# A decoder layer on one core: second scores by query halves, projections in their own PSUM bank, head loads in three parts

## The chip, the cores and the metric

The program runs on one core of a Trainium2 chip. The metric is the device time of one execution in microseconds (us). Before the change it is 1734.54 us, the median of three runs (1734.32 to 1734.67).

## The reference

One decoder layer on x of shape (4, 1024, 256), float32: self attention with 16 heads of 16 features, an added term that all heads share (a rotary part of 32 features), and a causal mask; then attention over a context of 77 rows; then a mixture of 8 experts, two per token; a residual and a layer norm close each of the three. The change touches only the self attention:

```python
c_kv = x @ W_kv_down                                   # 128 columns
k_rope = _rotary_apply(c_kv @ W_k_rope, cos, sin)      # 32 columns, one for all heads
k = (c_kv @ W_k_up).reshape(Bb, Tt, NH, HD)            # 16 heads of 16
v = (c_kv @ W_v_up).reshape(Bb, Tt, NH, HD)
q = (x @ W_q).reshape(Bb, Tt, NH, HD)
q_rope = _rotary_apply(x @ W_q_rope, cos, sin)
scores = jnp.einsum('bqhd,bkhd->bhqk', q, k)
scores = scores + jnp.einsum('bqr,bkr->bqk', q_rope, k_rope)[:, None]
scores = jnp.where(causal[None, None], -jnp.inf, scores / scale)
w = jax.nn.softmax(scores, axis=-1)
attn = jnp.einsum('bhqk,bkhd->bqhd', w, v).reshape(Bb, Tt, D_MODEL)
```

## The kernel before

**Periods.** The self attention goes through 16 periods G: batch row b = G // 4, and in it the group g = G % 4 of four heads. The exact softmax needs each query's maximum first, so scores are computed twice. The *first scores* (L791, 24 units per group, `S1_UNITS`) have queries on the partitions; VectorE (DVE) takes each row's maximum (L1304). The maxima are turned (L798), negated (L1312) and put as one more row into the query matrix `qs` by a DMA (`place_maxima`, L636). The *second scores* (L863 and L864, 48 units per period) have keys on the partitions; ScalarE (ACT) takes the exponential out of PSUM (L1137); POOL zeroes later keys in the diagonal blocks (L484); the *value products* (L879) accumulate from it, two steps at a time, and ACT copies their sums out (`copy_out`, L1120).

**Order on TensorE (PE).** All engines work their lists in order; the lists are written out by Python. In period G, PE runs the 48 units of second scores of group G: 12 steps (j, c) of four heads, j being the block of 128 keys and c the half of 512 queries, in the order (0,0) (0,1) (1,0) (1,1) (2,0) (2,1) (3,0) (3,1) (4,1) (5,1) (6,1) (7,1). Behind chosen units it runs an item of *side work*, at places that `side_of` sets from the costs in `COST` and `unit_cost`: the first scores of group G+1 from unit 1 to 36, the turn of the maxima last of these, and in the first three periods of a batch row four *projections* each for the next row (x turned, c, q, k, r for the rotary parts, v; two halves of 512 tokens). Four units of first scores of group G+2 follow behind units 43 to 46 (`AHEAD`).

**PSUM.** There are eight banks of 512 columns. Second scores alternate between banks 4 and 5; value products hold banks 6 and 7, one per query half; side work, first scores and projections alike, alternates between two slots of two banks (0 and 1, 2 and 3). `take_slot` makes PE wait until the item before in its slot has been read.

**A projection's way out.** For x, c, q, k ("split"): ACT copies the high part out of PSUM (`side_high`, queued behind the exponential of the next unit), DVE subtracts it to get the low part (`side_low`, queued behind the next maxima), and only that frees the slot. For r: two products and a sum on DVE (L1287, L1292), a copy on ACT (L1114), a subtraction on POOL (L472). For v: a copy on ACT (L1108). The parts of q and k go to DRAM (`save_parts`).

**Head loads.** SyncE's queue (SP) loads the group's rows of q and k from DRAM (L590) and, for g < 2, copies of the rotary rows from `rs` (L612), into one of two sets, by halves of 512 positions; `load_klow` loads k's low parts (L601). In period G, half 0 of group G+2 goes out behind unit 32 (`FREED`), half 1 behind unit 48. First scores of a group need half 0 from unit 0 of `S1_UNITS` and half 1 from unit 8 (`SECOND`); both waits stand in `s1_unit`.

Of the kernel before, what the change touches and what calls it, by code (L numbers as in the profile page):

```python
# [49 lines left out]
S2_STEPS = [(j, c) for j in range(NT) for c in range(2) if c == 1 or j < NT // 2]  # L50
# [3 lines left out]
FREED = 8 * HG  # L54
LAST_C0 = S2_STEPS.index((3, 0))
# [7 lines left out]
AHEAD_AT = 43  # L63


def unit_cost(n):
    i, hs = S1_UNITS[n]
    return len(hs) * (0.3 + 0.133 * (i + 1))


def side_of(G):

    b, g = divmod(G, NG)
    main = []
    if G + 1 < NGB:
        units = [("s", G + 1, n) for n in range(AHEAD, N_S1)]
        extra = [(name[0], b + 1, int(name[1])) for name in PROJ_IN[g]] if b + 1 < B else []
        gap = len(units) // (len(extra) + 1)
        for m, unit in enumerate(units):
            main.append(unit)  # L80
            if m % gap == gap - 1 and m // gap < len(extra):
                main.append(extra[m // gap])
        main.append(("t", G + 1, 0))
    costs = [unit_cost(it[2]) if it[0] == "s" else COST[it[0]] for it in main]
    placed, so_far = [], 0.0
    for it, cost in zip(main, costs):
        placed.append((BEGIN + int((END - BEGIN) * so_far / sum(costs)), it))
        so_far += cost
    if G + 2 < NGB:
        placed += [(AHEAD_AT + n, ("s", G + 2, n)) for n in range(AHEAD)]  # L90
    return placed


FIRST_ITEMS = [(name[0], 0, int(name[1])) for name in PROJ_FIRST]
# [14 lines left out]
SLOT = [m % 3 if m < N_FIRST else (m - N_FIRST) % 2 for m in range(len(ITEMS))]  # L109
BEFORE_IN_SLOT = [max([k for k in range(m) if SLOT[k] == SLOT[m]], default=None) for m in range(len(ITEMS))]  # L110
SPLITS = [m for m, it in enumerate(ITEMS) if KIND[it[0]] == "split"]
# [16 lines left out]
SAVE_AT = [[(k, it) for k, it in placed if it[0] in "qk"] for placed in SIDE]  # L128
# [14 lines left out]
def layer(nc, x, ctxT, mask, w_all, kwT, qw, vwT, qb, kb, vb, wrT, w1, w3, w2, ident, causal, before,  # L143
          numbers, filling, rope, out):
    ctx = ExitStack()
    with ctx:
# [140 lines left out]
        with nc.Block() as block:  # L287
# [41 lines left out]
            def _(dve):  # L329
                dve.memset(ps[:, 6:8, :], 0.0).then_inc(s_wl, 1)  # L330
# [88 lines left out]
        def item(kind, b, h):  # L419
            return ORDINAL[PLACE[(kind, b, h)]]  # L420

        def made(kind, b, h):

            return sum(KIND[it[0]] != "max" for it in ITEMS[:PLACE[(kind, b, h)] + 1])
# [28 lines left out]
        with nc.Block() as block:  # L453
            @block.gpsimd
            def _(pool):
# [9 lines left out]
                def rope_low(b, h):  # L465
                    pool.wait_ge(s_rh, item("r", b, h))
# [5 lines left out]
                    pool.tensor_tensor(rs[:, :, 1, cols], rt[:, 0, :, :], rs[:, :, 0, cols].bitcast(F32),  # L472
# [15 lines left out]
                for h in range(2):  # L488
                    rope_low(0, h)
                for G in range(NGB):  # L490
                    for u in range(N_PV):
                        for n in range((G * N_PV + u) * HG, (G * N_PV + u + 1) * HG):
                            for _, b, h in ROPE_AT.get(n - 4, ()):
                                rope_low(b, h)
# [83 lines left out]
            def _(sp):  # L578
                def load_heads(G, h):
# [3 lines left out]
                    if g == 0:  # L583
                        for s in s_stg:
                            sp.wait_ge(s, b * 64 + 32 * (h + 1))
                        sp.wait_ge(s_rs, b * 2 + h + 1)
                    for scr, dst, parts in ((scr_q, qs, (0, 1)), (scr_k, kas, (0, 0))):
                        for r, part in enumerate(parts):
                            src = scr[b:b + 1, part, g * HG * HD:(g + 1) * HG * HD, cols]
# [1062 lines left out]
```

## Time and profile before

| | us |
|---|---|
| median of three runs | 1734.54 |
| profiled execution | 1734.5 |
| its span, first to last instruction | 1732.4 |
| start-up, to the first second scores | 99.9 |
| 16 periods of self attention | 873.3 |
| context attention and routing, to about 1213 | 239.8 |
| experts and output | 519.4 |

Over the span PE is busy 1391.6 us (80%), DVE 804.1 (46%), ACT 651.2 (38%), POOL 393.9 (23%). A matmul's end is modelled, so a busy PE is not PE at its peak. The granted clock of TensorE is a share of 2.4 GHz: 1.00 is that, 0.50 is 1.2 GHz.

### The profile page before, as it was taken

How to read it: one execution, taken by the hardware profiler on the slowest of the kernel's cores; microseconds unless marked ns; L12 is line 12 of the kernel's file. 1: busy time of each engine (PE TensorE's matmuls, PEld its weight loads, DVE VectorE, ACT ScalarE, POOL GpSimd, SP SyncE). 2: the span in 40 equal slices, each digit the busy share in tenths (PEclk: the TensorE clock that was granted, in tenths of full speed). 3: DMA queues.
4: the chain of work that ended last, by engine and by line, in shares of the span. 5: the costliest groups of instructions: out<-in, count | busy, mean ns of one | idle time of the engine just before them, and what ended most of it. 6: DMA issues, size and time to landing. Idle time of an engine off the chain costs nothing.

```text
span 1732.4 us, 22349 instructions
## 1 busy us (share of the span) xinstructions
PE 1391.6 (80%) x6940; PEld 981.7 (57%) x6941; DVE 804.1 (46%) x2066; ACT 651.2 (38%) x1283; POOL 393.9 (23%) x567
## 2 busy tenths in 40 slices
PE   4788888889988888898999357665518999999990
PEld 3455555555554555555554147554416888888880
DVE  3564454445454355554652157845472333333335
ACT  2124445434444344354555213222243333333333
POOL 2101111102121011011111144454461222222224
PEclk9678899879989789998999766566558999999995
DMA  5924125621434441256320254320151111111118
GB/s 173 188 55 99 32 79 98 129 72 31 86 80 88 90 98 19 79 98 123 49 50 25 73 156 121 112 94 25 52 186 53 49 49 52 52 49 49 52 40 294
DMA packets 96316, 147.11 MB, mean 85 GB/s; under 512 B 15504, under 2 KB 50320, under 8 KB 96080
## 3 DMA queue, kind: packets, MB, share of 16 engines
q1 hardware_dynamic: 83632, 120.71, 29.6%
q0 software_dynamic: 6864, 20.01, 3.3%
q10 hardware_dynamic: 5744, 5.43, 1.0%
q8 instruction: 42, 0.69, 0.2%
q14 instruction: 34, 0.28, 0.1%
HBM read 77.62 MB, written 49.36 MB: 73 GB/s over the span
## 4 chain that ended last, share of the span: by engine, by line
PE 62%; DVE 14%; DMA 6%; POOL 5%; ACT 4%; issue 4%; SPq 3%; ACTq 0%; DVEq 0%; POOLq 0%
PE ps L1075 12%; PE ps L879 9%; PE ps L791 9%; PE ps L863 9%; PE ps L1062 7%; PE ps L864 6%; PE ps L758 4%; DMA kas<-kbs_rs 4%; DVE ps L1304 4%; DVE den L1364 3%; POOL xs L535 2%; ACT pT L1137 2%; PE ps L1083 2%; SPq L612 1%; PE ps L1045 1%
## 5 line engine op out<-in xcount | busy, mean ns | idle before, releaser
L1304 DVE CUSTOM_DVE_ANT_0 ps<-ps,tri_w 128x896 f32<-128x896 f32 (+7 forms) x512 | 379.9, 781 | 384.1 <-PE ps L791 382.5
L1137 ACT ACTIVATE pT<-ps 128x512 f32<-128x512 f32 (+3 forms) x768 | 361.8, 491 | 501.5 <-PE ps L864 497.1
L863 PE MATMUL ps<-qs,kas 97*128 97x512 f32 (+2 forms) x768 | 315.9, 414 | 26.0 <-ACT pT L1137 24.0
L791 PE MATMUL ps<-kas,qs 96*128 96x512 f32 (+2 forms) x768 | 244.7, 405 | 67.1 <-DMA kas<-kbs_rs 21.5
L484 POOL TENSOR_SCALAR_AFFINE_SELECT pT<-pT 128x256 f32<-128x256 f32 x256 | 109.7, 428 | 763.2 <-ACT pT L1137 763.1
L864 PE MATMUL ps<-qs,kbs_rs 96*128 96x512 f32 (+2 forms) x768 | 279.5, 365 | 0.0
L863 PEld LDWEIGHTS ps<-qs,kas 97*128 97x128 f32 x768 | 152.4, 198 | 195.0 <-ACT pT L1137 96.5
L791 PEld LDWEIGHTS ps<-kas,qs 96*128 96x128 f32 x768 | 147.0, 215 | 118.1 <-DVE nmax L1304 27.9
L879 PE MATMUL ps<-pT,vaug 128*17 128x512 f32 (+3 forms) x1536 | 171.9, 572 | 0.3 <-POOL pT L484 0.3
L864 PEld LDWEIGHTS ps<-qs,kbs_rs 96*128 96x128 f32 x768 | 155.1, 202 | 6.6
L1062 PE MATMUL ps<-w2s,hidT 128*128 x576 | 136.1, 379 | 0.8 <-ACT hidT L1247 0.8
L1075 PE MATMUL ps<-w13h,xbh 128*128 x288 | 120.7, 419 | 0.1
L1062 PEld LDWEIGHTS ps<-w2s,hidT 128*128 128x128 f32 x576 | 109.1, 190 | 18.6 <-issue 1.0
L1247 ACT ACTIVATE hidT<-ps 128x512 f32<-128x512 f32 x72 | 43.2, 599 | 189.5 <-PE ps L1083 189.5
L1075 PE MATMUL ps<-w13h,xbl 128*128 x288 | 114.1, 396 | 0.0
L1075 PE MATMUL ps<-w13l,xbh 128*128 x288 | 114.0, 396 | 0.0
L1557 DVE TENSOR_TENSOR hid<-ps,sil 128x512 f32<-128x512 f32 x72 | 49.8, 692 | 135.9 <-PE ps L1075 135.9
L1364 DVE RECIPROCAL den<-den 128x1024 f32<-128x1024 f32 x8 | 52.4, 6553 | 70.4 <-DMA den<-scr_o 70.4
L879 PEld LDWEIGHTS ps<-pT,vaug 128*17 128x17 f32 x1536 | 38.0, 105 | 73.5 <-issue 51.7
L459 POOL TENSOR_TENSOR mark<-nhalf 128x1 f32<-128x1 f32 x76 | 14.3, 188 | 284.0 <-DVE yb L1567 272.7
L564 POOL DMA_INDIRECT sums<-yb,ib x72 | 71.1, 987 | 33.2 <-issue 32.4
L1304 DVE DVE_READ_ACCUMULATOR2_ANT nmax<- 128x1 f32 x512 | 72.4, 141 | 0.1
(184 smaller groups left out, 1744.2 us busy)
## 6 DMA issues: line engine op xcount, KB each, us to landing
xb<-xs SPq DMA_DIRECT2D x72, 129.0 KB, 2.1
scr_q<-stg SPq DMA_DIRECT2D x16, 512.0 KB, 2.9
scr_k<-stg SPq DMA_DIRECT2D x16, 512.0 KB, 4.7
qs<-scr_q SPq DMA_DIRECT2D x64, 128.0 KB, 3.5
kas<-scr_k SPq DMA_DIRECT2D x64, 128.0 KB, 4.4
qs<-kbs_rs SPq DMA_DIRECT2D x32, 256.0 KB, 5.6
kas<-kbs_rs SPq DMA_DIRECT2D x32, 256.0 KB, 6.7
kbs_rs<-scr_k SPq DMA_DIRECT2D x64, 128.0 KB, 5.5
```

The source lines that it names most:

```text
L484: pool.affine_select(pT[:, U % DEEP_P, h:h + 2, 0:P], pT[:, U % DEEP_P, h:h + 2, 0:P], pattern=[[0, 2], [1, P]], compare_op=ALU.is_ge, fil ...
L564: pool.indirect_dma_start(out=sums[:, :], out_offset=bass.IndirectOffsetOnAxis(ib[:, d, :], 0), in_=yb[:, d, :], in_offset=None).then_inc( ...
L758: ins = pe.matmul(outp, a, w, start=first and n == 0, stop=n == len(terms) - 1)
L791: ins = pe.matmul(ps[:, slot + bank, 0:n_k], qs[0:KROWS, G % 2, h, i * P:(i + 1) * P], kas[0:KROWS, G % 2, h, k0:k0 + n_k], start=True, st ...
L863: pe.matmul(o, kas[:, G % 2, h, j * P:(j + 1) * P], qs[:, G % 2, h, w0:q1], start=True, stop=False)
L864: pe.matmul(o, kbs[:, h, j * P:(j + 1) * P], qs[0:KROWS, G % 2, h, w0:q1], start=False, stop=True).then_inc(s_s2, 1)
L879: ins = pe.matmul(ps[h * 32:h * 32 + HD + 1, 6 + c, q0 - c * HALF:HALF], vaug[:, b % 2, j, g * HG + h, :], pT[:, U % DEEP_P, h, 0:q1 - q0] ...
L1062: ins = pe.matmul(ps[:, 7, 0:D], hidT[:, p, c, :], wide(w2s, e, c), start=c == 0, stop=c == F // P - 1)
L1075: ins = pe.matmul(ps[:, bank + p, :], a[:, p, c, :], wide(w, e, part, c), start=k == 0, stop=k == len(terms) - 1)
L1137: act.activation(pT[:, U % DEEP_P, h, 0:q1 - q0], ps[:, 4 + n % 2, q0 - w0:q1 - w0], ACT.Exp, scale=ATT_SCALE).then_inc(s_exp, 1)
L1304: ins = dve.tensor_tensor_reduce(own_scores, own_scores, tri_w[:, T - n_k:T], 1.0, CAUSAL, ALU.add, ALU.max, col)
L1364: dve.reciprocal(den[:, H % 2, :, :], den[:, H % 2, :, :]).then_inc(s_rec, 1)
```

## The change

The order of the second scores becomes (0,0) to (3,0), then (0,1) to (7,1): the first query half is done after 16 units, and its keys after 32. The value products of both halves use bank 6; `copy_out` runs twice a period, 512 columns each, behind units 20 (half 0) and 4 of the next period (half 1). Projections are cut into items of one bank (o = 0, 1; c has one), all in bank 7, spread evenly over the units by count; `v1` moves to the fourth period. First scores keep the two slots of two banks for themselves; their places are now set by unit numbers (units 1 to 11 for the first four, 12 to 40 for the other 16, the turn at 41). During start-up the projections go round six single banks. SP loads q half 0 behind unit 16, k half 0 behind unit 32, and half 1 behind unit 48 as before. ACT's rotary copy comes 6 units behind its item in place of 9, POOL's subtraction 3 units behind that in place of 4.

```diff
-S2_STEPS = [(j, c) for j in range(NT) for c in range(2) if c == 1 or j < NT // 2]
+S2_STEPS = [(j, 0) for j in range(NT // 2)] + [(j, 1) for j in range(NT)]
-FREED = 8 * HG
+Q_FREED = NT // 2 * HG
+K_FREED = NT * HG
-PROJ_IN = (("x0", "c0", "q0", "k0"), ("r0", "v0", "x1", "c1"), ("q1", "k1", "r1", "v1"), ())
+PROJ_IN = (("x0", "c0", "q0", "k0"), ("r0", "v0", "x1", "c1"), ("q1", "k1", "r1"), ("v1",))
-COST = {"x": 2.6, "q": 2.6, "k": 2.6, "c": 1.6, "r": 2.6, "v": 1.6, "t": 0.8}
-BEGIN, END = 1, 37
+FIRST_AT, SECOND_AT, TURN_AT, AHEAD_AT = 1, 12, 41, 43
+N_RING = 6
+def units_of(name, b):
+    return [(name[0], b, int(name[1]), o) for o in range(1 if name[0] == "c" else 2)]
 def side_of(G):
...
+        for n in range(AHEAD, SECOND):
+            placed.append((FIRST_AT + (n - AHEAD) * (SECOND_AT - FIRST_AT) // (SECOND - AHEAD), ("s", G + 1, n)))
+        for n in range(SECOND, N_S1):
+            placed.append((SECOND_AT + (n - SECOND) * (TURN_AT - SECOND_AT) // (N_S1 - SECOND), ("s", G + 1, n)))
+        placed.append((TURN_AT, ("t", G + 1, 0)))
+        if b + 1 < B:
+            extra = [it for name in PROJ_IN[g] for it in units_of(name, b + 1)]
+            placed += [(2 + m * (TURN_AT - 5) // len(extra), it) for m, it in enumerate(extra)]
...
-SLOT = [m % 3 if m < N_FIRST else (m - N_FIRST) % 2 for m in range(len(ITEMS))]
+def bank_of(m):
+    if m < N_FIRST:
+        return m % N_RING
+    return (ORDINAL[m] - 1) % 2 * 2 if KIND[ITEMS[m][0]] == "max" else 7
...
-                rope_at.setdefault(n + 9, []).append(it)
+                rope_at.setdefault(n + 6, []).append(it)
...
 def scores_period(G):
...
-                    sp.wait_ge(s_s2, G * N_S2 + FREED)
-                    if G + 2 < NGB:
-                        load_heads(G + 2, 0)
+                    saves(G, 0, Q_FREED - 4)
+                    sp.wait_ge(s_s2, G * N_S2 + Q_FREED)
+                    if G + 2 < NGB:
+                        load_heads(G + 2, 0, 0)
+                    saves(G, Q_FREED - 4, K_FREED - 4)
+                    sp.wait_ge(s_s2, G * N_S2 + K_FREED)
+                    if G + 2 < NGB:
+                        load_heads(G + 2, 0, 1)
                     if G + 1 < NGB:
                         load_klow(G + 1, 0)
+                    saves(G, K_FREED - 4, N_S2)
...
 def pv_step(U):
-                    if u == 0 and G > 0:
-                        pe.wait_ge(s_oT, G)
+                    if j == 0 and U > 0:
+                        pe.wait_ge(s_oT, 2 * G + c)
...
-                        ins = pe.matmul(ps[h * 32:h * 32 + HD + 1, 6 + c, q0 - c * HALF:HALF],
+                        ins = pe.matmul(ps[h * 32:h * 32 + HD + 1, 6, q0 - c * HALF:HALF],
...
-                def copy_out(G):
-                    act.wait_ge(s_pv, (G + 1) * N_PV)
+                def copy_out(G, c):
+                    act.wait_ge(s_pv, G * N_PV + (LAST_C0 + 1 if c == 0 else N_PV))
...
+                            if u == 1 and h == 0 and G >= 1:
+                                copy_out(G - 1, 1)
+                            if u == LAST_C0 + 2 and h == 0:
+                                copy_out(G, 0)
-                        if u == 0 and G >= 1:
-                            copy_out(G - 1)
```

## Rows read from the trace of the kernel before

**Rows 1.** The page, part 4: the chain that ended last, by line.

```profile
...
PE ps L1075 12%; PE ps L879 9%; PE ps L791 9%; PE ps L863 9%; PE ps L1062 7%; PE ps L864 6%; PE ps L758 4%; DMA kas<-kbs_rs 4%; DVE ps L1304 4%; DVE den L1364 3%; POOL xs L535 2%; ACT pT L1137 2%; PE ps L1083 2%; SPq L612 1%; PE ps L1045 1%
...
```

**Rows 2.** Windows: stretch, length, busy by engine (PE, PEld, DVE, ACT, POOL), clock, DMA.

```profile
...
99.90:933.30 833.40, 743.39 (x3910) 456.69 (x3909) 417.32 (x1009) 380.81 (x770) 116.89 (x245) 0.90 0.35 74
...
```

**Rows 3.** Waits of PE, periods 0 to 14: us in total, times, longest.

```profile
...
PE ps L791 <- DMA kas<-kbs_rs: 21.5, 10, 4.4
PE ps L863 <- ACT pT L1137: 20.0, 67, 0.9
PE ps L791 <- DVE stg L1278: 14.5, 12, 1.6
PE ps L791 <- DVE xTl L1272: 9.4, 6, 1.7
PE ps L791 <- DVE ckl L1275: 8.2, 6, 1.4
PE ps L791 <- DVE nmax L1304: 5.4, 6, 1.6
PE ps L798 <- DVE nmax L1304: 4.6, 6, 0.8
PE ps L791 <- DVE rt L1287: 1.9, 6, 0.4
PE ps L791 <- ACT vaug L1108: 1.8, 6, 0.4
```

**Rows 4.** Timeline, period 9: start, length, what, [idle before <- releaser].

```profile
...
673.78 0.39 PE L758 MATMUL ps<-xTl,wh 128*128 128x512 f32 x1
...
675.18 0.59 ACT L1099 ACTIVATE ckh<-ps 128x512 fp32r<-128x512 f32 x1
...
676.76 0.69 DVE L1275 TENSOR_TENSOR ckl<-ps,ckh 128x512 fp32r<-128x512 f32 x1
...
677.50 0.74 PE L791 MATMUL ps<-kas,qs 96*128 96x512 f32 x2 [1.44 <-DVE ckl L1275]
...
```

**Rows 5.** Windows: behind that wait, and at the end of period 13.

```profile
...
678.10:681.50 3.40, 3.40 (x10) 2.63 (x9) 1.95 (x3) 1.20 (x2) 0.41 (x1) 0.50 1.09 135
...
886.30:889.70 3.40, 3.40 (x19) 0.69 (x18) 0.61 (x4) 0.53 (x2) 0.49 (x2) 0.51 0.02 5
...
```

**Rows 6.** Windows: single periods 1, 5, 8, 13 and 15.

```profile
...
162.20:219.20 57.00, 51.41 (x278) 31.78 (x277) 30.26 (x71) 26.59 (x53) 9.58 (x17) 0.91 0.25 47
397.50:453.00 55.50, 49.91 (x279) 31.46 (x278) 30.40 (x73) 26.58 (x53) 9.59 (x17) 0.94 0.26 48
567.90:636.40 68.50, 58.88 (x275) 36.61 (x274) 28.96 (x72) 26.44 (x53) 6.53 (x16) 0.80 0.39 93
...
848.40:891.80 43.40, 41.90 (x243) 25.07 (x242) 24.51 (x66) 23.65 (x49) 6.54 (x16) 0.96 0.30 50
...
933.30:973.20 39.90, 34.60 (x208) 17.16 (x208) 0.00 (x0) 23.71 (x51) 6.95 (x17) 1.00 0.07 21
...
```

**Rows 7.** Lines by form, period 9: busy us, mean ns of one.

```profile
...
L1272 DVE TENSOR_TENSOR xTl<-ps,xTh 128x1024 fp32r<-128x1024 f32 x1 | 1.2, 1221 | 0.0
...
L1097 ACT ACTIVATE xTh<-ps 128x1024 fp32r<-128x1024 f32 x1 | 1.0, 1017 | 0.0
...
L1275 DVE TENSOR_TENSOR ckl<-ps,ckh 128x512 fp32r<-128x512 f32 x1 | 0.7, 686 | 0.0
...
```

**Rows 8.** Timeline of SP: half 1 of group 9, start of period 8.

```profile
...
568.13 0.78 SPq L590 DMA_DIRECT2D qs<-scr_q  x2
...
571.19 2.28 SPq L612 DMA_DIRECT2D kas<-kbs_rs  x2
...
```

**Rows 9.** Timeline of PE, period 8: the first scores that need it.

```profile
...
579.54 1.01 PE L791 MATMUL ps<-kas,qs 96*128 96x512 f32 x2 [2.81 <-DMA kas<-kbs_rs]
...
```

**Rows 10.** Timeline of POOL, start-up: the first rotary item.

```profile
...
43.17 2.34 POOL L472 TENSOR_TENSOR kbs_rs<-rt,kbs_rs 32x1024 fp32r<-32x1024 f32 x1 [22.22 <-ACT kbs_rs L1114]
...
```

**Rows 11.** Waits in period 15, which has no side work.

```profile
...
PE ps L863 <- ACT pT L1137: 4.0, 16, 0.5
...
```

More of the change, by code:

```diff
@@ L61 @@
 AHEAD = 4
-BEGIN, END = 1, 37
[L63 to L68, printed above, removed]
+FIRST_AT, SECOND_AT, TURN_AT, AHEAD_AT = 1, 12, 41, 43
+N_RING = 6
+def units_of(name, b):
+    return [(name[0], b, int(name[1]), o) for o in range(1 if name[0] == "c" else 2)]
 def side_of(G):
     b, g = divmod(G, NG)
-    main = []
+    placed = []
     if G + 1 < NGB:
[L76 to L88, printed above, removed]
+        for n in range(AHEAD, SECOND):
[6 more added lines that the diff above has]
+            placed += [(2 + m * (TURN_AT - 5) // len(extra), it) for m, it in enumerate(extra)]
@@ L417, in layer, with item, made @@
         FREES = {"max": s_s1r, "split": s_pl, "rope": s_rr, "v": s_vc}
[L419 to L424, printed above, removed]
+        def item(*it):
+            return ORDINAL[PLACE[it]]
+        def made(*it):
+            return sum(KIND[k[0]] != "max" for k in ITEMS[:PLACE[it] + 1])
         def x_parts(b, h):
@@ L488, in _ @@
                 for h in range(2):
-                    rope_low(0, h)
+                    for o in range(2):
+                        rope_low(0, h, o)
                 for G in range(NGB):
@@ L636, in place_maxima, with saves @@
                     sp.dma_start(qs[KROWS:KROWS + 1, G % 2, :, :].bitcast(F32), nmaxT[:, :].bitcast(F32)).then_inc(s_mx, 16)
+                def saves(G, lo, hi):
+                    for k, (name, b, h, _) in SAVE_AT[G]:
+                        if lo <= k < hi:
+                            save_parts(name, b, h)
                 def scores_period(G):
@@ L659, in scores_period @@
                     sp.wait_ge(s_s2, (G + 1) * N_S2)
-                    if G + 2 < NGB:
-                        load_heads(G + 2, 1)
+                    for which in range(2):
+                        if G + 2 < NGB:
+                            load_heads(G + 2, 1, which)
                     if G + 1 < NGB:
@@ L669, in _ @@
                 for h in range(2):
-                    load_heads(0, h)
-                load_heads(1, 0)
+                    for which in range(2):
+                        load_heads(0, h, which)
+                for which in range(2):
+                    load_heads(1, 0, which)
                 load_klow(0, 0)
-                load_heads(1, 1)
+                for which in range(2):
+                    load_heads(1, 1, which)
                 load_klow(0, 1)
@@ L806, in proj @@
                     elif name in "cqr":
-                        pe.wait_ge(s_pl, item("x", b, h))
+                        pe.wait_ge(s_pl, item("x", b, h, 1))
                     if name in "rkv":
-                        pe.wait_ge(s_pl, item("c", b, h))
-                    slot = take_slot(m)
+                        pe.wait_ge(s_pl, item("c", b, h, 0))
+                    bank = take_bank(m)
                     xh, xl = x_parts(b, h)
@@ L814, in proj @@
                         rows = xa2 if (b, h) == (0, 1) else xa
-                        for c in range(2):
-                            for t in range(HB):
-                                ins = pe.transpose(ps[:, slot + c, t * P:(t + 1) * P], rows[:, t, c * P:(c + 1) * P], idf[:, :])
+                        for t in range(HB):
+                            ins = pe.transpose(ps[:, bank, t * P:(t + 1) * P], rows[:, t, o * P:(o + 1) * P], idf[:, :])
                     elif name == "c":
@@ L1091, in _, with side_high @@
             def _(act):
-                def side_high(name, b, h):
-                    m = PLACE[(name, b, h)]
-                    slot = 2 * SLOT[m]
-                    act.wait_ge(s_pr, made(name, b, h))
+                def side_high(name, b, h, o):
+                    bank = BANK[PLACE[(name, b, h, o)]]
+                    act.wait_ge(s_pr, made(name, b, h, o))
                     if name == "x":
-                        act.activation(x_parts(b, h)[0][:, :, :], ps[:, slot:slot + 2, :], ACT.Copy).then_inc(s_ph, 1)
+                        act.activation(x_parts(b, h)[0][:, o, :], ps[:, bank, :], ACT.Copy).then_inc(s_ph, 1)
@@ L1266, in side_low @@
                 def side_low(m):
-                    name, b, h = ITEMS[m]
-                    slot = 2 * SLOT[m]
+                    name, b, h, o = ITEMS[m]
+                    bank = BANK[m]
                     dve.wait_ge(s_ph, ORDINAL[m])
```

172 lines of the change are left out of this document (81 added, 91 removed).

## The prediction

> **What bounds the kernel now.** I read the chain of waits by line first, then windows over the self attention, then its waits, then single places. The chain [rows 1] runs through TensorE in the stage that the change touches (L879, L791, L863, L864, L758); the one transfer high in it is the rotary copy into `kas`. The window over periods 0 to 14 [rows 2] shows PE busy in 743 of 833 us, DVE in half, ACT in less than half, POOL in 14%: PE's list is the bound, and what makes PE wait or run slowly is the time to be had. There are three such things.
>
> First, the holds of the two shared slots. PE's waits [rows 3] show first scores (L791) waiting for the reader of a projection two items before: 14.5 + 9.4 + 8.2 + 1.9 us for DVE's subtractions and rotary products, 1.8 for the copy of v, and 5.4 for maxima, six times, of which I count all, since the long ones stand behind a rotary item on DVE. Sum 41.2. One is seen in full [rows 4]: the last product of c starts at 673.78, ACT copies at 675.18, DVE gets to the subtraction at 676.76, behind a maximum, and PE goes on at 677.50 after 1.44 us of idling.
>
> Second, head loads: 21.5 us in ten waits [rows 3].
>
> Third, the clock. Over periods 0 to 14 the granted share is 0.90 [rows 2]: 0.10 x 833.4 = 83.3 us of full-speed clock are missing; some 2.4 of that is the end of a low stretch from start-up, so 81. The low stretches stand behind waits: right after the 1.44 us hold of period 9 the clock is at 0.50 for 3.4 us [rows 5]. What a missing us costs is read from periods 1 and 5, which have the same list: 57.0 us at 0.91 against 55.5 at 0.94 [rows 6], so 0.09 x 57.0 - 0.06 x 55.5 = 1.8 us of clock for 1.5 of time, 0.83 each. I take 0.85 (PE waiting for others anyway would make it less, 1 is the upper end), so 81 x 0.85 = 69 us of time hang on the clock.
>
> The profiled execution took 1734.5 us, its span 1732.4, 2.1 us around it; the median of the runs is 1734.54, so sums against the one hold for the other.
>
> **The change part by part.**
>
> *Holds.* First scores now have the two slots to themselves; a projection's reader no longer stands in their slot. DVE still takes its items in the listed order, so the maxima stand behind a subtraction of 0.69 us [rows 7] or behind a rotary half. But the next first scores in the list have their maxima ahead of the subtraction, and it is the fourth item behind the projection, not the second, that needs a maximum from behind it. So 41.2 goes; I put 3 us back for rotary halves (below: 0; above: the 1.9 + 5.4 of now). DVE is busy 30.3 of 57.0 us in period 1 [rows 6] and gets two subtractions of 0.69 for one of 1.22 [rows 7], some 0.15 more for each pair, about a microsecond a period: it fits even in 50 us. ACT pays 2 x 0.59 for 1.02 [rows 4, 7], also about a microsecond a period on an engine that is busy 26.6 of 57.0: 0, hidden by PE's list; up to 10 us over the nine projecting periods if each copy stands in front of an exponential that PE waits for.
>
> *Bank 7.* A projection unit waits for the reader of the one before. From c's last product to the end of its subtraction are 677.45 - 673.78 = 3.7 us [rows 4]; with seven units in 36 places they stand five units apart, and a unit lasts 55.5 / 48 = 1.16 us in period 5, 1.0 if the period falls to 49: 5 us. No wait, with 1.3 us to spare; the matmuls of a projection are the same in number and size.
>
> *Turn of the maxima.* It waited for the last maxima 4.6 us in six periods, about 0.77 each [rows 3]; in projecting periods other holds had covered it. Now it stands at unit 41, two units behind the last first scores, in all 15: 9 x 0.77 = +7 (0 to 15).
>
> *Head loads.* For half 0, q's DMAs leave behind unit 16, and only k's stand behind unit 32. The same loads of half 1 show the rate: the first is issued at 568.13, k's rotary copies at 571.19 [rows 8], and PE is released at 579.54 [rows 9], 11.4 us after the start. With q's four issues gone from in front, k's are some 2 us earlier in SP's queue and have half the bytes ahead; they should land some 7 us behind unit 32, and unit 43 comes 11 units of about 1 us later: these waits, four or five of the ten, go. Half 1 is loaded as before, but is needed behind unit 12 in place of unit 9. In period 8 PE came there at 579.54 - 2.81 - 568.13 = 8.6 us [rows 8, 9] and will come some 1.3 to 2.2 us later (an estimate: three more units of about 1 us, narrower ones, less the first scores that now stand behind them). So 2.81 becomes about 0.6 to 1.5, and the six such waits some 5 us together. 21.5 - 5 = 17 (10 to 21.5). SP's new wait at unit 16 has the saves of q (made at unit 22 or later, or at 8 and then ahead of it) behind it, and the row of maxima comes last as before: nothing is held up.
>
> *Order of second scores, one bank for value products.* The units are the same. Narrow steps (256 columns or less) now come in sequence: units 8 to 15 beside 40 to 47. The trace has no such run with first scores in it. Nearest rows: period 15, second scores alone, lasts 39.9 us with PE busy 34.6; period 13 adds all first scores, PE busy 41.9, but lasts 43.4 [rows 6]. So 7.3 us of busy PE cost 3.5: 3.8 us are hidden in PE's waits for ACT. If the new places hide nothing, that is +3.8 a period, +57 over 15; if they hide all, -3.5 a period. I take 0: the first scores are spread over the units 1 to 40 about as before. PE's wait on the copy of half 0 (unit 20, wanted behind unit 27) has behind it in PE's queue all the rest, but six units of cover; a copy of 512 columns takes 0.6 us in place of 1.0. 0 (-6 to +6). POOL's zeroing comes four steps in a row, but POOL is busy 6.5 of 43.4 us [rows 6]: 0.
>
> *Start-up.* POOL's 2.34 us for a rotary item [rows 10] becomes two pieces, the first beside DVE's second half. No row shows a piece; between half and all of 2.34 each, I take half, and with the shorter copies -2 (-4 to +1).
>
> *Clock.* What stays? Period 13 has no hold and no load wait, yet its clock falls at its end [rows 5]; it misses 0.04 x 43.4 = 1.7 us [rows 6]. I leave that in all 15 periods and once more in the six that still wait for half 1: 21 x 1.7 x 0.85 = 31. So 69 - 31 = 38 come back (0 to 69).
>
> The trace bears both ways on whether short waits alone drop the clock: period 15 makes PE wait for ACT 16 times, 0.5 us at most [rows 11], at 1.00 all through [rows 6]; the end of period 13 falls to 0.51. The Trainium skill ("TensorE: Matmul & The Clock Gate", section "A second HAM failure mode: psum-queue depth-cycling") speaks against the change here: it tells of a kernel whose cycling through PSUM banks left PE so many micro-idles between groups of matmuls that the clock kept swinging between its two levels, and the second scores go on cycling through two banks. By that rule this term would be 0, which is the first rival.
>
> Sum: -41 + 3 + 7 - 17 + 0 - 2 - 38 = -88, and 1734.5 - 88 = 1646.5.
>
> **The rivals.** (1) The clock does not come back: PE's short waits for ACT, 20.0 us in 67 pieces [rows 3], keep it falling. For it: the end of period 13. Against it: period 15, and that period 13 as a whole runs at 0.96. Time: 1734.5 - 41 + 10 - 17 - 2 = 1684.5.
> (2) The holds move: a projection's chain of 3.7 us is longer with ACT and DVE late, and PE, in order, waits at bank 7 or for maxima behind DVE's subtractions as long as it waited at the slots. For it: only 1.3 us to spare. Only loads and start-up gain, with some 8 us of their clock: 1734.5 - 17 - 2 - 8 = 1707.5.
> (3) Slower: the new places of the first scores hide nothing. The wide ones stand at units 17 to 39, where the second scores are wide and PE full, and the narrow run leaves PE to ACT's pace. Price +57 as above, and the drops that went with the holds come with those waits, so no clock comes back: 1684.5 + 57 = 1741.5. It decides from 50 / 15 = 3.3 us a period. Against it: the old list had the same narrow end of a period.
> (4) All the clock and all load waits go, nothing is put back but 3 at the turn: 1734.5 - 41 + 3 - 21.5 - 69 - 2 = 1604.
>
> **How the numbers follow.** Forecast 0.54, rival (1) 0.20, (2) 0.10, (3) 0.07, (4) 0.07, no change that shows 0.02. The predicted time is the forecast's, 1646. The range 1604 to 1700 leaves out (3), most of (2) and half of (4). About 0.2% (3.5 us) is what a measurement of this kernel can tell from no change: faster 0.91, within it 0.02, slower 0.07.
>
> **What would show it.** In the waits, L791 behind `stg`, `xTl`, `ckl` gone; any L758 behind those names would be rival (2). L791 behind `kas` at about 5 us, only at unit 12. Periods of kinds 0, 1, 2 (G % 4) at 50 to 54 us in place of 55 to 69, with a clock of 0.95 or more; 0.90 as before speaks for (1). Idling of L863 behind ACT growing from 20 us to 60 or more speaks for (3). The prediction is wrong if PE's waits go and the time does not, or if the clock term is far from 38.

## The result, and the profile after

The changed kernel takes 1576.42 us (median; 1574.63 to 1577.38), the kernel before 1734.43 beside it: ratio 0.9091, 95% interval 0.9075 to 0.9106. The forecast was 1646.5 with a range of 1604 to 1700; the time lies 28 us below the range. The sign was right and the size was not: the change gives 158 us, not 88.

The profiled spans are 1732.4 and 1574.6 us. Nearly all of the difference lies in the periods: the start-up takes 95.7 us in place of 99.9, the 16 periods 718.4 in place of 871.2 (counted to the last exponential), everything behind them 760.5 in place of 761.2.

The chain by line of the kernel after answers to [rows 1] (L803 is the old L791, L873 and L874 the second scores, L889 the value products, L770 the projections):

```profile
...
PE ps L1085 13%; PE ps L873 10%; PE ps L803 8%; PE ps L889 8%; PE ps L1072 8%; PE ps L874 7%; PE ps L770 5%; DVE den L1373 3%; POOL xs L539 3%; PE ps L1093 2%; ACT pT L1146 2%; DVE ps L1313 2%; DMA kas<-kbs_rs 2%; PE ps L1055 1%; POOL ar L520 1%
...
```

Windows of the kernel after: periods 0 to 14 (with [rows 2]), then the single periods 1, 5, 8, 13 and 15 (with [rows 6]). Columns as there: busy time of PE, PEld, DVE, ACT and POOL, then the granted clock.

```profile
...
95.70:772.90 677.20, 650.17 (x3911) 425.77 (x3910) 426.76 (x1045) 376.85 (x815) 113.99 (x251) 1.00 0.41 91
144.50:192.00 47.50, 44.98 (x279) 29.83 (x278) 31.84 (x77) 26.29 (x57) 9.33 (x18) 1.00 0.28 57
328.30:375.90 47.60, 45.08 (x279) 29.92 (x278) 31.93 (x77) 26.28 (x57) 9.34 (x18) 1.00 0.30 56
465.10:513.60 48.50, 45.87 (x276) 30.66 (x274) 29.00 (x75) 25.84 (x57) 6.50 (x16) 1.00 0.54 131
691.50:732.40 40.90, 39.45 (x244) 24.89 (x244) 25.34 (x68) 22.93 (x50) 6.50 (x16) 1.00 0.27 53
772.90:814.10 41.20, 36.88 (x200) 17.54 (x200) 0.00 (x0) 22.57 (x51) 6.50 (x16) 0.92 0.06 20
...
```

Read the clock column first: from 0.90 to 1.00 over 15 periods. Periods that took 57.0, 55.5 and 68.5 us take 47.5, 47.6 and 48.5. Period 13 loses the low end that it had at 0.51 [rows 5]. Only the last period, which has no side work, is longer than before (41.2 against 37.8 to its last exponential) and now runs at 0.92.

PE's waits in periods 0 to 14 of the kernel after, all that the view lists (with [rows 3]; us in total, times, longest; L810 is the turn):

```profile
...
PE ps L873 <- ACT pT L1146: 13.9, 41, 0.7
PE ps L810 <- DVE nmax L1313: 10.3, 12, 0.9
PE ps L803 <- DMA kas<-kbs_rs: 2.3, 4, 1.1
```

Every hold of a slot is gone from this view; ten waits for head loads became four. The longest stands in period 8, behind the load whose first DMA goes out at 465.34 (SP's timeline, then PE's, with [rows 8, 9]):

```profile
...
465.34 0.78 SPq L594 DMA_DIRECT2D qs<-scr_q  x2
...
469.59 1.49 SPq L615 DMA_DIRECT2D kas<-kbs_rs  x2
...
```

```profile
477.57 0.62 PE L803 MATMUL ps<-kas,qs 96*128 96x512 f32 x2 [1.05 <-DMA kas<-kbs_rs]
```

The data came 12.2 us behind the first issue; three units more left 1.05 us of waiting. And this is the place of [rows 4], the hold of c in period 9, in the timeline of the kernel after:

```profile
...
547.81 0.39 PE L770 MATMUL ps<-xTl,wh 128*128 128x512 f32 x1
...
548.51 0.63 PE L803 MATMUL ps<-kas,qs 96*128 96x512 f32 x2
...
549.21 0.59 ACT L1108 ACTIVATE ckh<-ps 128x512 fp32r<-128x512 f32 x1
...
549.93 0.63 PE L803 MATMUL ps<-kas,qs 96*128 96x512 f32 x2
...
550.32 0.69 DVE L1286 TENSOR_TENSOR ckl<-ps,ckh 128x512 fp32r<-128x512 f32 x1
...
```

The way out still takes 3.2 us (547.81 to 551.01), but both first scores behind it run before it is done.

One view was not read before the forecast: the waits of the weight loads (PEld), which run ahead of the matmuls. First the kernel before, side work's lines only, then the kernel after:

```profile
...
PEld ps L791 <- DMA kas<-kbs_rs: 24.4, 10, 4.7
PEld ps L791 <- DVE stg L1278: 18.0, 12, 2.0
PEld ps L791 <- DVE nmax L1304: 14.9, 38, 1.8
PEld ps L791 <- DVE xTl L1272: 11.1, 6, 2.0
PEld ps L791 <- DVE ckl L1275: 10.1, 6, 1.9
PEld ps L798 <- DVE nmax L1304: 7.0, 6, 1.2
...
PEld ps L791 <- ACT vaug L1108: 3.7, 6, 0.6
PEld ps L791 <- DVE rt L1287: 3.4, 6, 0.6
...
```

```profile
...
PEld ps L810 <- DVE nmax L1313: 13.2, 15, 1.0
...
PEld ps L803 <- DMA kas<-kbs_rs: 3.3, 5, 1.3
PEld ps L803 <- DVE nmax L1313: 2.6, 14, 0.2
...
```

The same waits sum to 92.6 us before, where the matmul row showed 67.3; after, to 19.1, where it shows 12.6. Matmul ends are modelled, so the matmul row can count part of a wait as a busy matmul; weight loads overlap matmuls, so their row can count as a wait what was still work.

**An account.** Take the length of periods 0 to 14, subtract the clock lost (half the length of the stretches at 0.50) and the weight-load waits of the side work (PEld rows of first scores, turn and projections, with the few that stand below the rows shown). What is left is the rest (rounded, as all figures here):

| us, periods 0 to 14 | length | clock lost | waits | rest |
|---|---|---|---|---|
| before | 833.4 | 82.6 | 93.2 | 657.6 |
| after | 677.1 | 3.2 | 19.3 | 654.7 |
| difference | -156.3 | -79.4 | -73.9 | -2.9 |

Over the kernels before and after and all eighteen runs below, whose lengths go from 671 to 833 us, the rest is 633 to 667. So the account explains the large differences, and none of under some 20 us.

It does not show that the weight-load row is the right price of a wait. By the matmul row's waits of the side work the rest would be 683 before and 661 after, 22 us apart; with PE's waits for ACT taken in (20.0 and 13.9) it is 663 and 647, 16 us apart, and over all twenty profiles 645 to 666, no wider than the rest above. So of the 158 us some 16 are unexplained by one row and about none by the other, and the account can't choose between them. The run e1 below says more.

### The profile page after: what moved, and what is told of

The parts are those of the page before. It is cut to its first block, busy times and chain, and to the rows that moved or that the text cites. A ratio compares the mean times of both kernels' runs of the same rounds, so it can differ in the third digit from the quotient of the medians.

```text
span 1574.6 us, 22556 instructions
## 1 busy us (share of the span) xinstructions
PE 1296.6 (82%) x6940; PEld 947.9 (60%) x6941; DVE 815.7 (52%) x2114; ACT 648.9 (41%) x1339; POOL 390.7 (25%) x575
## 4 chain that ended last, share of the span: by engine, by line
PE 68%; DVE 10%; POOL 6%; issue 5%; ACT 4%; DMA 4%; SPq 2%; ACTq 0%; DVEq 0%; POOLq 0%
PE ps L1085 13%; PE ps L873 10%; PE ps L803 8%; PE ps L889 8%; PE ps L1072 8%; PE ps L874 7%; PE ps L770 5%; DVE den L1373 3%; POOL xs L539 3%; PE ps L1093 2%; ACT pT L1146 2%; DVE ps L1313 2%; DMA kas<-kbs_rs 2%; PE ps L1055 1%; POOL ar L520 1%
## 5 line engine op out<-in xcount | busy, mean ns | idle before, releaser
L1146 ACT ACTIVATE pT<-ps 128x512 f32<-128x512 f32 (+3 forms) x768 | 357.8, 492 | 359.7 <-PE ps L874 354.9
L873 PE MATMUL ps<-qs,kas 97*128 97x512 f32 (+2 forms) x768 | 301.6, 396 | 18.6 <-ACT pT L1146 17.8
L874 PE MATMUL ps<-qs,kbs_rs 96*128 96x512 f32 (+2 forms) x768 | 268.3, 351 | 0.0
L487 POOL TENSOR_SCALAR_AFFINE_SELECT pT<-pT 128x256 f32<-128x256 f32 x256 | 105.6, 414 | 580.4 <-ACT pT L1146 579.8
L873 PEld LDWEIGHTS ps<-qs,kas 97*128 97x128 f32 x768 | 145.0, 189 | 151.2 <-ACT pT L1146 79.6
L803 PE MATMUL ps<-kas,qs 96*128 96x512 f32 (+2 forms) x768 | 218.6, 369 | 6.1 <-DVE nmax L1313 3.0
L803 PEld LDWEIGHTS ps<-kas,qs 96*128 96x128 f32 x768 | 139.5, 198 | 39.6 <-DVE nmax L1313 15.5
L874 PEld LDWEIGHTS ps<-qs,kbs_rs 96*128 96x128 f32 x768 | 147.1, 191 | 4.4
L889 PE MATMUL ps<-pT,vaug 128*17 128x512 f32 (+3 forms) x1536 | 145.4, 496 | 0.3 <-POOL pT L487 0.3
L1373 DVE RECIPROCAL den<-den 128x1024 f32<-128x1024 f32 x8 | 52.4, 6553 | 68.5 <-DMA den<-scr_o 68.5
L889 PEld LDWEIGHTS ps<-pT,vaug 128*17 128x17 f32 x1536 | 35.4, 97 | 71.7 <-issue 48.5
```

The costliest lines, as they stand in the source:

```text
L487: pool.affine_select(pT[:, U % DEEP_P, h:h + 2, 0:P], pT[:, U % DEEP_P, h:h + 2, 0:P], pattern=[[0, 2], [1, P]], compare_op=ALU.is_ge, fil ...
L803: ins = pe.matmul(ps[:, bank0 + bank, 0:n_k], qs[0:KROWS, G % 2, h, i * P:(i + 1) * P], kas[0:KROWS, G % 2, h, k0:k0 + n_k], start=True, s ...
L873: pe.matmul(o, kas[:, G % 2, h, j * P:(j + 1) * P], qs[:, G % 2, h, w0:q1], start=True, stop=False)
L874: pe.matmul(o, kbs[:, h, j * P:(j + 1) * P], qs[0:KROWS, G % 2, h, w0:q1], start=False, stop=True).then_inc(s_s2, 1)
L889: ins = pe.matmul(ps[h * 32:h * 32 + HD + 1, 6, q0 - c * HALF:HALF], vaug[:, b % 2, j, g * HG + h, :], pT[:, U % DEEP_P, h, 0:q1 - q0], st ...
L1146: act.activation(pT[:, U % DEEP_P, h, 0:q1 - q0], ps[:, 4 + n % 2, q0 - w0:q1 - w0], ACT.Exp, scale=ATT_SCALE).then_inc(s_exp, 1)
```

## The experiments

Theory: PE's waits go, and the low clock goes with the long ones. Rival: the new order and places are a gain of their own, whatever becomes of the waits. Ratios are to the kernel before on the same chip. The changed kernel was run again beside e5, e6 and e7 (c_after: 1576.77 us, 0.908) and beside g7 (c2_after: 1576.83, 0.9087); for the other runs the ratios are the fairer comparison.

> The changed kernel unaltered, on the same chip as the three others, to compare them with: 1576 if the chip is the one of the first result, otherwise the same ratio to the kernel before, 0.909.

**Parts of the change undone.** e1_shared: projections back in the two slots.

```diff
-    return (ORDINAL[m] - 1) % 2 * 2 if KIND[ITEMS[m][0]] == "max" else 7
+    return (m - N_FIRST) % 2 * 2
```

> The changed kernel (1576.4 us), but projection items share the two slots of the first scores again (one bank of a slot each); order, places, loads as changed. Theory A (the holds are the larger part of the gain; each costs what the weight-load row shows, some 0.4 us more than the matmul row, and the clock on top): first scores wait behind DVE and ACT again, 63 one-bank items at about 0.8 us, 40 to 50 us, the clock falls back to about 0.94 in projecting periods, 1650 (1630 to 1680). Theory B (most of the gain beyond the forecast is the order of the second scores; holds cost only what the matmul row shows and little clock): 1600 or less.

1609.09 us, 0.9243 (0.9204 to 0.9281). The holds are back, but none over 1.2 us, and the clock is hardly touched (PE's waits, then the window of periods 0 to 14):

```profile
...
PE ps L803 <- DVE stg L1289: 10.5, 12, 1.2
PE ps L810 <- DVE nmax L1313: 10.2, 12, 0.9
PE ps L803 <- DVE ckl L1286: 6.0, 6, 1.0
...
```

```profile
...
95.20:808.00 712.80, 663.86 (x3911) 426.66 (x3910) 429.45 (x1045) 376.14 (x815) 113.98 (x251) 0.99 0.39 86
...
```

So holds cost some 30 us with almost no help of the clock: 32 by the medians, 27 by the ratios. Of the 36 us that the profiled length grows, 3 are lost clock. The weight-load waits rise by 45 us, those of the matmul row by 23. Two of these holds in the weight-load row:

```profile
...
PEld ps L803 <- DVE stg L1289: 17.8, 18, 1.6
...
PEld ps L803 <- DVE ckl L1286: 7.9, 6, 1.4
...
```

So in this execution 32 us of length stand against 23 in the matmul row and 45 in the weight-load row: the price of a hold lies between the two (by the ratios, hardly above the matmul row).

e2_qlate: q half 0 issued behind unit 32, with k. e3_second9: half 1 needed from unit 9.

```diff
                     sp.wait_ge(s_s2, G * N_S2 + Q_FREED)
-                    if G + 2 < NGB:
-                        load_heads(G + 2, 0, 0)
...
                     if G + 2 < NGB:
+                        load_heads(G + 2, 0, 0)
                         load_heads(G + 2, 0, 1)
```

```diff
-FIRST_AT, SECOND_AT, TURN_AT, AHEAD_AT = 1, 12, 41, 43
+FIRST_AT, SECOND_AT, TURN_AT, AHEAD_AT = 1, 9, 41, 43
```

> The changed kernel, but q's half 0 is loaded behind unit 32 together with k's. Theory A (the early q load takes k out of the waits): first scores at unit 43 wait for the rotary copy in periods of kind 2 and 3, about 1.5 to 2 us in each of six or seven, and the clock falls there: 1590 to 1600. Theory B (the load is hidden anyway, the other changes gave the time): 1577.

> The changed kernel, but first scores reach half 1 at unit 9 in place of 12. Theory A (a wait costs itself and the clock behind it): six waits for the rotary copy grow by 2 to 2.5 us each to about 15 us, each longer than a microsecond drops the clock for 3.4 us or more (1.7 us or more of full-speed clock): 1600 to 1610. Theory B (waits cost themselves alone): 1588.

e2 1593.13 us, 0.9155 (0.9119 to 0.9192); e3 1606.04, 0.9236 (0.9199 to 0.9273). In e2 the waits for `kas` rise from 2.3 to 9.7 us, the clock lost from 3.2 to 18.9, the length by 20.6 in the profiled run, which was the slowest of four. The early load of q is worth 12 us by the ratios, 16 by the medians. In e3 six waits are back, and each has a low stretch of the clock with it. The sum of them, the longest (period 7), and the stretch beside that one:

```profile
...
PE ps L803 <- DMA kas<-kbs_rs: 20.4, 6, 4.4
...
```

```profile
444.85 1.01 PE L803 MATMUL ps<-kas,qs 96*128 96x512 f32 x2 [4.37 <-DMA kas<-kbs_rs]
```

```profile
...
442.60:449.40 6.80, 4.55 (x20) 2.40 (x24) 1.78 (x4) 0.77 (x2) 0.41 (x1) 0.50 0.37 92
...
```

18 us more of waiting (20.4 against 2.3) and 16 more of lost clock (19.1 against 3.2) are 34 together; the length grew by 30.

e4_turn36: the turn at unit 36, last first scores before it, projections kept. e5_last37: the turn at 41, but the last first scores at 37.

```diff
-FIRST_AT, SECOND_AT, TURN_AT, AHEAD_AT = 1, 12, 41, 43
+FIRST_AT, SECOND_AT, TURN_AT, AHEAD_AT = 1, 12, 36, 43
...
-            placed += [(2 + m * (TURN_AT - 5) // len(extra), it) for m, it in enumerate(extra)]
+            placed += [(2 + m * 36 // len(extra), it) for m, it in enumerate(extra)]
```

```diff
-            placed.append((SECOND_AT + (n - SECOND) * (TURN_AT - SECOND_AT) // (N_S1 - SECOND), ("s", G + 1, n)))
+            placed.append((SECOND_AT + (n - SECOND) * (TURN_AT - 2 - SECOND_AT) // (N_S1 - SECOND), ("s", G + 1, n)))
```

> The changed kernel, but the first scores are over at unit 34 and the maxima are turned at unit 36, so units 37 to 42 have no first scores behind them; projections stay. Theory A (narrow units without side work empty PE enough that the clock falls, with no wait of a microsecond): drops at the end of most of 14 periods, 1.7 us of clock each, 1590 to 1600. Theory B (only waits of a microsecond or more drop the clock): no drops, 1570 to 1578.

> The changed kernel, but the last first scores stand at unit 37 in place of 39, the turn still at 41, so that PE finds the maxima done. Theory A (the turn's wait costs nothing net, since PE would wait for ACT there): the 0.85 us waits at the turn go, the time stays within 4 us of the changed kernel. Theory B (14 x 0.85 us on the path): 12 us less.

e4 1583.03 us, 0.9097 (0.9061 to 0.9133); e5 1580.04, 0.9094 (0.9066 to 0.9123): neither can be told from the changed kernel. The turn's waits fall from 10.3 us to 1.7 and to nothing, and the time doesn't fall. Other things came in their place: lost clock (12.0 and 7.1 us against 3.2) and waits for ACT (17.5 and 15.6 against 13.9). With both kernels' PE waits and lost clock summed, e4 has 3 us more than the changed kernel and e5 3 us less, while their lengths are 9 and 3 us more. So the turn's waits cost less than they measure, though the account above counts them in full. In e4 there are four low stretches, at units 41 to 45, with no wait over 0.7 us in that part of the period. The one in period 6, behind six units without side work:

```profile
...
421.10:424.50 3.40, 3.40 (x19) 0.71 (x17) 0.61 (x4) 0.38 (x1) 1.21 (x3) 0.50 0.00 0
...
```

**Parts done alone on the kernel before.** e7_places has the changed kernel's places, `v1` moved too, projections whole and in the old slots. f2_end42 moves one constant, the end of the places by cost.

```diff
-BEGIN, END = 1, 37
+BEGIN, END = 1, 42
```

f1_half1 keeps the end at 37 and holds half 1 back to unit 12; f4_projplaces gives only the projections the even places (first scores by cost, `v1` moved); f6_cutonly cuts projections into items of one bank and copies value sums out by halves (order, loads and places as before; start-up and the places of the rotary copies as in the changed kernel). Their cores:

```diff
+    for part, cs_, lo, hi in ((main[:cut], costs[:cut], BEGIN, 12), (main[cut:], costs[cut:], 12, END)):
...
+            placed += [(2 + m * 36 // len(extra), it) for m, it in enumerate(extra)]
...
+    return [(name[0], b, int(name[1]), o) for o in range(1 if name[0] == "c" else 2)]
```

> The kernel before with the new places alone (first scores at units 1 to 11 and 12 to 40, turn at 41, v1 in the fourth period); projections whole, two banks wide, in the shared slots; old order, old loads. Theory A (whole items hold a slot 1.1 to 1.6 us long, and those holds drop the clock; the places only shorten the waits for half 1): waits behind DVE stay near 40 us, clock in projecting periods 0.89 to 0.94, 1695 to 1715. Theory B (cutting the items brings nothing, the places do): like e6_oldorder.

> The kernel before with the side work spread by cost over units 1 to 41 in place of 1 to 36, the turn last. Theory A (units 37 to 42 without side work emptied PE at the end of a period, and first scores packed closer made the holds bite): low clock at units 41 to 43 goes, half 1 is needed about a unit later, holds shorten a little, 1690 to 1715. Theory B (no matter): 1725 to 1737.

> The kernel before with one thing changed: the first scores of half 1 start no earlier than behind unit 12 (first part of the list spread over units 1 to 12, the rest over 12 to 37, by cost as before). Theory A (the later need of half 1 is the main thing in the new places): the six waits for half 1 shrink from 16.5 us to about 5 and the low clock behind them goes, 1700 to 1715. Theory B (it is the room between a projection and the next first scores): 1720 to 1730.

> The kernel before with the projections alone moved: whole, but at even distances (from unit 2, 9 or 12 units apart, v1 in the fourth period), while the first scores keep places by cost from 1 to 36, without room left for projections. Theory A (the distance between projections and first scores is what made the new places worth 86 us): 1665 to 1690. Theory B (it is the first scores' own places, later half 1 and work up to unit 40): 1720 to 1740.

> The kernel before with the projections cut into one-bank items and the value sums copied out by halves, but the old order, old loads, shared slots and places by cost up to unit 36. Theory A (cutting shortens a hold below a microsecond, so the clock in projecting periods rises from 0.82 to 0.94 to about 0.97 and the time falls by the clock's 40 to 50 us and some of the holds): 1660 to 1690. Theory B (cutting is worth the 15 us that it was worth with the new places): 1715 to 1722.

| | us | ratio (interval) | length | clock lost | waits | rest |
|---|---|---|---|---|---|---|
| e7_places | 1651.36 | 0.9524 (0.948 to 0.9567) | 752.3 | 31.5 | 71.4 | 649.4 |
| f2_end42 | 1634.45 | 0.9412 (0.9377 to 0.9447) | 729.9 | 22.8 | 56.5 | 650.6 |
| f1_half1 | 1695.08 | 0.9733 (0.9696 to 0.977) | 802.2 | 60.4 | 75.1 | 666.7 |
| f4_projplaces | 1690.2 | 0.9703 (0.9664 to 0.9742) | 791.3 | 46.7 | 101.6 | 643.1 |
| f6_cutonly | 1707.0 | 0.9817 (0.9782 to 0.9852) | 806.8 | 52.7 | 113.0 | 641.0 |

f2's one constant gives two thirds of what the whole change gives. PE's waits show how: longer distances let the readers of a projection finish in many places (stg 14.5 to 4.2, ckl 8.2 to 3.6, xTl 9.4 to none), and period 9, with the same work in the same banks, takes 47.3 us at 1.00 in place of 55.5 at 0.94 (the windows of f2, then of the kernel before):

```profile
...
PE ps L791 <- DMA kas<-kbs_rs: 14.7, 10, 3.9
...
PE ps L791 <- DVE stg L1278: 4.2, 3, 1.4
PE ps L791 <- DVE ckl L1275: 3.6, 3, 1.2
...
```

```profile
...
555.10:602.40 47.30, 45.07 (x278) 29.69 (x277) 30.33 (x73) 26.71 (x53) 8.86 (x17) 1.00 0.26 46
...
```

```profile
...
636.40:691.90 55.50, 49.92 (x279) 31.42 (x278) 30.39 (x73) 26.60 (x53) 9.59 (x17) 0.94 0.21 39
...
```

The rest is the same within what the account can tell, so no gain of the places beside the waits shows. The cut alone gives more waits than before, and less clock lost. Its waits are shorter: of over 1.4 us, f6 has 19 in periods 0 to 14, the kernel before 25, and 11 low stretches stand behind waits of 1.2 us or more in place of 25.

e6_oldorder is the changed kernel with the old order of second scores, value banks 6 and 7, q and k loaded together behind unit 32, projections cut but in the shared slots:

```diff
-S2_STEPS = [(j, 0) for j in range(NT // 2)] + [(j, 1) for j in range(NT)]
+S2_STEPS = [(j, c) for j in range(NT) for c in range(2) if c == 1 or j < NT // 2]
...
-Q_FREED = NT // 2 * HG
+Q_FREED = NT * HG
...
-    return (ORDINAL[m] - 1) % 2 * 2 if KIND[ITEMS[m][0]] == "max" else 7
+    return (m - N_FIRST) % 2 * 2
```

> The changed kernel with the old order of the second scores, value products in two banks, and so projections (still cut into one-bank items) in the shared slots and all of half 0 loaded behind unit 32; places as changed. Against e1_shared (1609 us) it lacks the new order and the early q load. Theory A (the new order by itself hides first scores better, about 1 to 1.5 us in each period, beside the 12 to 17 us of the early load): 1640 to 1650. Theory B (the order only allows the early load and the free bank): 1621 to 1628.

1636.26 us, 0.9419 (0.9379 to 0.9459). From before to after in steps: places 1651, cut 1636, order and early load of q 1609 (e1), a bank of their own 1577. But the steps are worth what the others leave: the cut gives 15 us behind the new places and 32 (ratio 0.9817) alone.

**Banks and places crossed.** g4_bycost37 and g2_bycost are the changed kernel with places by cost, to 36 and to 41; g1_cut42 is f6 with the end at 42; g5_end42half12 is f2 with f1's edit. The edits are the lines shown for f1 and f2.

> The changed kernel with the side work placed by cost over units 1 to 36 as before (half 1 still not before unit 12), its banks, order and loads kept. If the places carry most of the gain whatever the banks are (places alone were worth 86 us, their end at 42 alone 105), 1640 us or more and holds are back. If a bank of their own makes the places all but indifferent (the turn at 36 cost 6 us), 1580 to 1595.

> The same with the end at 42. If the even grid of the changed kernel is what gives it, 1600 us or more. If only the holds and waits count, 1572 to 1582, and faster than the changed kernel only by the turn's waits, at most 5 us.

> The kernel with the cut alone (1707 us), its side work spread to unit 41. If cut and places add, 1707 - 105 = 1602 us. If both remove the same holds, 1630 to 1660; if the cut in shared slots makes holds of its own that the places don't touch, 1660 or more.

> The kernel before with its side work placed by cost to unit 41, and the first scores of half 1 not before unit 12: no bank, order or load is changed. With the end alone it took 1634.5 us, with 14.8 us of waits for kas left. If waits and the clock lost behind them are all that is left between it and the changed kernel: about 12 us of waits and as much of clock go, 1605 to 1615. If pressing the later first scores together puts new holds in their place, 1630 or more.

g4 1609.07 us, 0.9275 (0.9251 to 0.9298); g2 1592.49, 0.917 (0.9138 to 0.9202); g1 1650.78, 0.9495 (0.9465 to 0.9525); g5 1632.07, 0.939 (0.9365 to 0.9414). Neither of the sharp expectations for g4 and g2 held: with the old end the banks, order and loads (and half 1 held back to unit 12) give 127 us, room to unit 41 a further 17, the even grid 16. Places and banks remove the same holds: places to 41 gave 102 us in the old slots (f2), 17 in the new. In g4 PE waits at bank 7 (L787 is a projection's matmul), which is the forecast's rival (2), at 12 us in place of its 41:

```profile
...
PE ps L787 <- DVE stg L1306: 6.2, 12, 1.0
PE ps L820 <- DMA kas<-kbs_rs: 5.9, 5, 1.9
PE ps L787 <- DVE xTl L1300: 4.7, 6, 1.0
...
```

g1 is 14 to 16 us slower than f2 (by ratios and medians), which has the same end and whole projections: the cut, worth 32 us with the old end, costs time with the new one. g5 is no faster than f2, the second branch of its expectation: its waits for `kas` fall from 14.7 to 4.5, but first scores pressed together behind unit 12 hold again, and the clock lost is the same (22.9 against 22.8):

```profile
...
PE ps L794 <- DVE stg L1281: 9.6, 6, 1.7
PE ps L794 <- DVE xTl L1275: 4.8, 3, 1.6
PE ps L794 <- DMA kas<-kbs_rs: 4.5, 6, 1.2
...
```

Of the expectations for these fifteen runs, e2, e3, e5, g1 and g5 came out within one of their branches and f4 at its edge; e1, e4, e6, e7, f1, f6, g2 and g4 fell beside both, and f2 gave far more than either. So the single steps were forecast badly, even with the result known.

**A version that may beat both.** In g2 the period with the rotary parts and v is shorter than in the changed kernel, though the others are longer. g7_hybrid takes its places for that period alone.

```diff
+    if g == 1 and b + 1 < B:
+        return side_by_cost(G)
```

> The changed kernel with one edit: in the second period of each batch row but the last (the one with the rotary and value projections) the side work is placed by cost over units 1 to 41, half 1 not before unit 12, as in g2; all other periods as changed. That period takes 45.9 us in g2 and 47.5 in the changed kernel. If a period's length is its own places' doing, 3 x 1.6 = 5 us less than the changed kernel run beside it. If the later start of what the next period loads takes it back, no difference.

> The changed kernel once more, as the measure for the run beside it: about 1577 us.

1569.98 us, 0.9064 (0.9031 to 0.9097); the intervals of g7 and c2 overlap, so the ratio does not settle it. The profile shows the gain where it was looked for (periods 0 to 14, then period 1, of g7):

```profile
...
95.90:767.30 671.40, 648.27 (x3911) 425.65 (x3910) 422.34 (x1043) 379.06 (x815) 113.15 (x251) 1.00 0.41 92
144.70:190.50 45.80, 44.38 (x278) 29.86 (x277) 30.37 (x77) 26.92 (x57) 9.05 (x18) 1.00 0.29 59
...
```

Periods 1, 5 and 9 take 45.8 us against 47.5 in c2, 5.1 together. The other 2 to 3 us of the difference are a wait of 1.6 us for `kas` in c2's period 7 with a low stretch behind it.

## Why the prediction was wrong

The sources of the gain were right (holds, head loads and the clock behind them), the main terms too small.

- **The step that failed: clock, -38 forecast, -79 measured (82.6 us lost before, 3.2 after).** "I leave that in all 15 periods and once more in the six that still wait for half 1": none of these 21 drops is left in periods 0 to 14; the 3.2 us are the end of the low stretch from start-up. At the prediction's own price of 0.85 the 79 us are 67 us of time, 29 more than the forecast; at a price of 1 they are 41 more.

  The drop of period 13 was taken for a fixture of every period, on one row. The trace before speaks against it: of its 15 periods only 1, 11 and 13 have a low stretch at units 41 to 45 without a wait of 1.2 us or more close before it, period 12, with the same list as 13, has none there, and period 14, which lacks even the four units of first scores behind unit 43, runs at 1.00:

```profile
...
891.80:933.30 41.50, 39.62 (x235) 24.00 (x233) 22.79 (x55) 23.64 (x50) 6.53 (x16) 1.00 0.18 39
...
```

  For the six waits for half 1: of up to 1.1 us they have no low stretch in the changed kernel, of 2.6 to 4.4 us one each time (e3).

  What removed the stretches at the end of periods is shown in part. In period 13 of the kernel before, units 37 to 42 had no side work, and the change fills them to 41. Counted over all profiles, 51 such stretches in all:

| | periods | with such a stretch |
|---|---|---|
| old order, side work to unit 36 or 37 (before, f1, f4, f6) | 60 | 25 |
| old order, to 41 (e6, e7, f2, g1, g5) | 75 | 14 |
| new order, to 36 (e4, g4) | 30 | 8 |
| new order, first scores to 37, turn at 41 (e5) | 15 | 3 |
| new order, first scores to 39 or more (after, c_after, c2_after, e1, e2, e3, g2, g7) | 120 | 1 |

  Filling alone is not enough: f2, with its side work up to 41, has four, one in period 13 again:

```profile
...
783.30:786.70 3.40, 3.40 (x18) 0.93 (x11) 0.54 (x4) 0.08 (x1) 0.41 (x1) 0.50 0.04 9
...
```

  It takes the new order, or the loads that come with it, as well; which of the two is not settled.
- **Holds and loads, too small by 7 to 26 us.** The rows of PE's matmuls gave 41.2 + 21.5 + 4.6 us, the forecast's net 48 (41 + 17 - 3 - 7). All holds went, nothing was put back for rotary halves. By the same rows the waits fell by 55, by the weight-load rows by 74 (61.2 + 24.4 + 7.0 before), and e1 puts the price of a hold between the two. With the weight-load row and a price of 1 for the clock the sum is -153, and -4 for the start-up: as measured. With the matmul row and 0.85 it is -126. How the some 30 us between these two sums divide stays open.
- **The price of the clock**, 0.85, was not measured by itself: the account takes 1, and in e3, where waits and lost clock rise by 34 us together, the length rises by 30.
- **Head loads**: forecast 17, by the same rows 21.5 to 2.3, 19; the wait at unit 12 at most 1.1 where 0.6 to 1.5 was said.
- **Turn**: forecast +7, the rows rise from 4.6 to 10.3; but in e4 and e5, where they are gone, no time was won.
- **Order and places, 0**: the rest moved by 2.9 us, PE's waits for ACT fell from 20.0 to 13.9, and rival (3) is out. What the 0 hid is that the old places are also a cause of the holds: the new ones, put on the kernel before, gave 83 us (e7, ratio 0.9524) with no change of banks. The forecast gave all holds to the shared slots.
- **Bank 7**: 3.2 us for the way out of c where 3.7 was said, no wait in the changed kernel, 12 us when crowded (g4).
- **Start-up**: -2 said, -4.2 measured. POOL's 2.34 us [rows 10] became two pieces of 1.26 to 1.29, so the estimate of half was right.
- **Rivals.** (1) is out: PE still waits 41 times for ACT, at 1.00. The Trainium skill ("TensorE: Matmul & The Clock Gate", section "A second HAM failure mode: psum-queue depth-cycling") tells of a kernel that cycles through PSUM banks and whose clock swings under many micro-idles. The trace does not show that here: the second scores still cycle through two banks, and 14 whole periods run at 1.00. (4), all clock and load waits gone, came closest, at a chance of 0.07: 1604 against 1576. Of the 28 us, 12 would be its price of 0.85 in place of 1, and 2 are the start-up; the others stay open as above.

Also not settled: how much of the 27 us between e6 and e1 is the order and how much the early q (12 to 16 us by e2, where the other changes stand); and why q's hold stays in f2 though its slot is wanted five units later.

## What to carry to other kernels

Read the waits of the weight loads beside those of the matmuls: here the cost of a hold lay between the two. Check a sum by subtracting lost clock and waits from the stage's length in several versions, and see how far the rest scatters before a small difference is explained. Try the one-constant edit first: moving side work apart gave two thirds of what the whole change gave, and places and banks remove the same waits, so their gains must not be added. Before a low stretch of the clock that stands in one period is charged to all, count it in all: here three of 15 had it.

## What the runs showed of the hardware

Over all twenty profiles, from some 40 us into period 0 to the end of period 14, I counted PE's waits in the matmul row at full clock, and those with a low stretch beginning in the wait or within three to four units behind it:

| wait, us | number | with a low stretch |
|---|---|---|
| 0.3 to 0.8 | 408 | 44 |
| 0.8 to 1.2 | 267 | 40 |
| 1.2 to 1.4 | 52 | 22 |
| over 1.4 | 113 | 91 |

Of the 174 low stretches (0.50, so 1.2 GHz) 112 stand so behind a wait of 1.2 us or more; of the other 62, 51 begin at units 41 to 45. So most low stretches stand at two kinds of place: behind a wait of over 1.4 us, and at the end of a period, among narrow second scores. These are counts, not a rule: 22 of the 113 longest waits have none, side work up to unit 41 did not always prevent those at the end (table above), and the last period, narrow units with no side work at all, fell to 0.92 in the changed kernel with no wait over 0.3 us, and was at 1.00 before.
